# Splitting the third tile's output product over two slots of a hand-ordered attention stage

## The chip, the cores and the metric

The kernel runs on all 8 cores of one Trainium2 chip. Each core runs the same program on its own 512 tokens; the cores exchange nothing. The metric is the device time in microseconds of the slowest core. The engines are named as the profile names them: PE (TensorE), with PEld for its weight loads, DVE (VectorE), ACT (ScalarE), POOL (GpSimd) and SP (SyncE), which here only issues transfers.

## The reference

One transformer layer on `x` of shape (2, 2048, 512), in float32: windowed attention with rotary positions, and a mixture of experts behind it. Cut to what matters:

```python
x = x + layernorm(attention(layernorm(x)))
x = x + layernorm(ffn(layernorm(x)))
# attention: 16 heads of 32, 4 key/value heads; each query sees the 128 keys up to itself
# and 16 first ones
scores = einsum('bhqd,bhkd->bhqk', q_c, k_c) * scale
attn = softmax(where(allowed, scores, -inf))
y = einsum('bhqk,bhkd->bhqd', attn, v_c)
return y @ Wo + bo
# ffn: a shared expert and 8 experts (512 -> 128 -> 512, GELU), the two best of the 8 weighted
```

## The kernel before, in words

A core's 512 tokens are 4 tiles of 128. The attention of a tile is done in 4 chunks, one for each group of 4 heads, so there are 16 chunks (`CHUNKS`), and the order of the work is written out by hand in 16 slots, `for c in SLOTS`, once for each engine. Engines meet only at semaphores, and each engine takes its instructions in order.

The chain of one chunk `c`: PE computes scores (line 440), in two halves, the second of which waits until the exponentials of heads 2 and 3 of the chunk before have left the score banks; DVE adds the mask and takes the maxima (line 1101); ACT takes the exponentials (line 717); in the next slot PE transposes them in two groups (`pm`, line 449, and `pr`, line 453), and ACT (`pT_main`, line 668) and DVE (`pT_rest`, line 1092) empty the banks. Once the four chunks of a tile are through, PE turns the inverse sums (`inverse_transposes`, line 460) and multiplies with V (`values`, line 478) into bank y. DVE scales them to `yT` (line 1116), ACT copies the high part `yT_hi`, POOL forms the low part `yT_lo` (line 930).

Products are made in a 32-bit format of less precision, from high and low parts: three groups of four matmuls of 128x512 each, high with high (line 488), high with low of the weights (line 491), low with high (line 494). `out_product(t)` runs all twelve of tile `t`'s output product into bank y, and `OUT_SLOTS` says in which slot: 6, 11 and 15 for tiles 0, 1 and 2; tile 3 comes behind the slots. DVE adds the bias (`out_bias`, line 1124); variance, residual and the second layer norm follow, and `x2_transposes` (line 501), `x2_high` on ACT and `x2_low` on DVE (line 1149) bring the result into the form that the experts' products need.

`turns()` lists every use of a PSUM bank in PE's order and gives it a bank; `take` checks this order. `wait_full` waits until PE has completed a use, by one common count `t_full`, `wait_emptied` until its bank has been read.

In slot 15 PE does: the scores of chunk 15, the transposes of chunk 14, `out_product(2)`. Behind the slots: `x2_transposes(1)`, the transposes of chunk 15, `inverse_transposes(3)`, `values(3)`, the first half of `down(0)`, `out_product(3)`, `logits`, and so on. ACT does `y_high(2)` at the start of slot 14, ahead of the exponentials of chunk 14; in slot 15 the exponentials of chunk 15, `pT_main` of chunk 14 and the copies `down_high(2)` and `down_high(3)` (`wd_hi`); then `x2_high(1)` and `widen_inverses(3)`. DVE does `variance_x1(1)` in slot 14, then the maxima of chunk 15, `pT_rest` of chunk 14, `xn2_out(1)` (`xn`, line 1029), `out_bias(2)`, `inverses(3)`, `x2_low(1)`.

Of the kernel before, what the change touches and what calls it, by code (L numbers as in the profile page):

```python
# [63 lines left out]
SPLIT_ORDER = [K_PART, *range(Q_PART, PARTS), V_PART]  # L64
CHUNKS = TILES * REP
SLOTS = range(CHUNKS)
OUT_SLOTS = [6, 11, 15]


class Steps:  # L70
# [13 lines left out]
def turns():  # L84

    uses = [(("xT", 0), "t0"), (("xT", 1), "t1"), (("xT", 2), "t2"), (("k", 0), "s0"), (("xT", 3), "s2"),
            (("q_first", 0), "y"), (("q", 1), "t0")]
    late = {0: [("k", 1), ("q", 2)],
            1: [("q", 3)],
            2: [("vT", 0)],  # L90
            3: [("vm", 0), ("vr", 0)],
            4: [("xT", 4), ("xT", 5)],
            5: [("k", 2)],
            6: [("q", 4), ("out", 0)],
            7: [("q", 5)],
            8: [("q", 6)],
            9: [("q", 7)],
            10: [("vT", 1), ("x2T", 0)],
            11: [("out", 1)],
            12: [("vm", 1), ("vr", 1)],  # L100
            15: [("out", 2), ("x2T", 1)]}
    rotation = []
    for c in SLOTS:
        if c % REP == 1 and c > REP:
            rotation += [("inv", c // REP - 1)]
        if c:
            rotation += [("pm", c - 1), ("pr", c - 1)]
        rotation += late.get(c, [])
    rotation += [("pm", CHUNKS - 1), ("pr", CHUNKS - 1), ("inv", TILES - 1), ("x2T", TILES - 2)]
    i = 0  # L110
    for use in rotation:
        i += use not in IN_Y
        uses.append((use, "y" if use in IN_Y else f"t{i % T_BANKS}"))
    out_last = uses.index((("x2T", TILES - 2), uses[-1][1]))
    uses.insert(out_last, (("out", TILES - 1), "y"))
    uses.append((("x2T", TILES - 1), "y"))
    return uses
# [3 lines left out]

IN_Y = {("vr", 0), ("vr", 1), ("out", 0), ("out", 1), ("out", 2)}
TURNS = turns()
ORDER = [use for use, _ in TURNS]
BANK_OF = dict(TURNS)


def build(nc, ins, out):
# [5 lines left out]
    def sem(name):  # L134
        return keep.enter_context(nc.semaphore(name))

    with keep:
# [89 lines left out]
        ld_wd, ld_wu, ld_up, ld_pick, st_out = (sem(n) for n in ("ld_wd", "ld_wu", "ld_up", "ld_pick", "st_out"))  # L227
        w_hi_ready, w_lo_ready = sem("w_hi_ready"), [sem(f"w_lo_ready{m}") for m in range(PARTS)]
        wo_hi_ready, wo_lo_ready, pool_set, gate_hi, gate_lo = (sem(n) for n in ("wo_hi_ready", "wo_lo_ready", "pool_set", "gate_hi", "gate_lo"))
        t_full, s_full, y_full = sem("t_full"), sem("s_full"), sem("y_full")  # L230
        emptied = {name: sem(f"emptied_{name}") for name in dict.fromkeys(n for n, _ in ORDER) if name not in ("k", "q_first")}
        xn_ready = [sem(f"xn_ready{n}") for n in range(SETS)]
        xTh_ready, var_in, rs_in, shifted_in = (sem(n) for n in ("xTh_ready", "var_in", "rs_in", "shifted_in"))
# [19 lines left out]
        def psum_of(use):  # L253
            return banks[BANK_OF[use]]

        def wait_full(engine, use):
            engine.wait_ge(t_full, ORDER.index(use) + 1)

        def wait_emptied(engine, use):
            if use[0] == "k":  # L260
# [108 lines left out]
        def _(pe):  # L369
            used = []  # L370

            def take(*use):
                assert ORDER[len(used)] == use, (ORDER[len(used)], use)
                used.append(use)
                wait_bank(pe, use)
                return psum_of(use)

            def x_transposes(n):
                pe.wait_ge(xn_ready[n], 1)
                bank, rows = take("xT", n), rows_of(n)  # L380
                for c in range(KC):
                    last = nc.tensor.transpose(bank[:, c * rows:(c + 1) * rows], xn_rows(n)[:, c * P:(c + 1) * P], ident[0:rows, 0:rows])
                last.then_inc(t_full, 1)
# [16 lines left out]
            def keys(part):  # L400
                projection(("k", part), K_PART, K_COLS[part], K_SETS[part])

            def value_rows(group):
                projection(("vT", group), V_PART, GROUPS[group], GROUP_SETS[group])

            def queries(n):
                projection(("q", n) if n else ("q_first", 0), Q_PART + n % REP, Q_GROUPS[n // REP], GROUP_SETS[n // REP])
# [13 lines left out]
            def scores(c):  # L421
                t, r = divmod(c, REP)
                group = t // 2
                if r == 0:
                    pe.wait_ge(k_roped[min(t, 2)], 1)
                if c == 0:
                    pe.wait_ge(q_first, 1)
                    wait_emptied(pe, ("xT", 3))
                elif group or r:
                    pe.wait_ge(q_roped, group * REP + r)  # L430
                else:
                    pe.wait_ge(q_first, t + 1)
                for g in range(KV):
                    if c and g % 2 == 0:
                        pe.wait_ge(exp_done, (c - 1) * KV + g + 2)
                    head = slice(g * HD, (g + 1) * HD)
                    for h in range(2):
                        b = 2 * t + h
                        at = BLOCK_AT[b] - Q_GROUPS[group].start
                        last = nc.tensor.matmul(s_bank[g][h * HALF:(h + 1) * HALF, 0:WINDOW], qT[head, r, group, at:at + HALF],  # L440
                                                kT[head, WINDOW_AT[b]:WINDOW_AT[b] + WINDOW], start=True, stop=True,
                                                tile_position=(g * HD, h * HALF))
                    last.then_inc(s_full, 1)

            def p_transposes(c):
                pe.wait_ge(exp_done, (c + 1) * KV)
                bank = take("pm", c)
                for g in range(KV):
                    last = nc.tensor.transpose(bank[:, g * P:(g + 1) * P], probs[:, c % 2, g, 0:P], ident[:, :])  # L449
                last.then_inc(t_full, 1)  # L450
                bank = take("pr", c)
                for g in range(KV):
                    last = nc.tensor.transpose(bank[0:REST, g * P:(g + 1) * P], probs[:, c % 2, g, P:WINDOW], ident[:, :])  # L453
                last.then_inc(t_full, 1)

            def inverse_transposes(t):
                pe.wait_ge(inv_rows_ready, t + 1)
                bank = take("inv", t)
                for r in range(REP):
                    last = nc.tensor.transpose(bank[:, r * P:(r + 1) * P], inv_rows[:, r * KV:(r + 1) * KV, :].rearrange("p g d -> p (g d)"), ident[:, :])  # L460
                last.then_inc(t_full, 1)
# [18 lines left out]
                            if h and s:  # L480
                                last.then_inc(y_full, 1)

            def out_product(t):
                bank = take("out", t)
                pe.wait_ge(yh_ready, t + 1)
                pe.wait_ge(wo_hi_ready, len(HALVES))
                for r in range(REP):
                    nc.tensor.matmul(bank[:, :], yT_hi[:, r, :], wo_hi[:, r, :], start=(r == 0), stop=False)  # L488
                pe.wait_ge(wo_lo_ready, len(HALVES))
                for r in range(REP):  # L490
                    nc.tensor.matmul(bank[:, :], yT_hi[:, r, :], wo_lo[:, r, :], start=False, stop=False)  # L491
                pe.wait_ge(yl_ready, t + 1)
                for r in range(REP):
                    last = nc.tensor.matmul(bank[:, :], yT_lo[:, r, :], wo_hi[:, r, :], start=False, stop=(r == REP - 1))  # L494
                last.then_inc(t_full, 1)

            def x2_transposes(t):
                pe.wait_ge(xn2_ready, t + 1)
# [21 lines left out]
            for c in SLOTS:  # L520
                scores(c)
                if c % REP == 1 and c > REP:
                    inverse_transposes(c // REP - 1)
                    values(c // REP - 1)
                if c:
                    p_transposes(c - 1)
                if c == 0:
                    keys(1)
                if c < 2:
                    queries(c + 2)  # L530
                if c == 2:
                    value_rows(0)
                if c == 3:
                    value_transposes(0)
                if c == 4:
                    x_transposes(4)
                    x_transposes(5)
                if c == 5:
                    keys(2)
                if c in (6, 7, 8, 9):  # L540
                    queries(c - 2)
                if c == 10:
                    value_rows(1)
                    x2_transposes(0)
                if c in OUT_SLOTS:
                    out_product(OUT_SLOTS.index(c))
                if c == 12:
                    value_transposes(1)

# [57 lines left out]
            last = TILES - 1  # L607
# [2 lines left out]
            inverse_transposes(last)  # L610
            values(last)
            down(0, first_tiles)
            out_product(last)
            pe.wait_ge(gate_lo, 1)
            logits(0)
            logits(1)
# [16 lines left out]
            for e in range(UNITS - BUFS):  # L633
# [12 lines left out]
                for j in range(TILES):  # L646
                    last = up(e, j)
# [789 lines left out]
```

## Time and profile before

| what | value |
|---|---|
| time, median of 3 runs | 161.11 us (160.94 to 161.53) |
| time of the profiled execution | 160.06 us |
| its spans, cores 0 to 7 | 158.3, 157.1, 156.4, 157.6, 156.4, 157.1, 157.0, 158.1 us |
| its mean granted clocks, cores 0 to 7 | 0.984, 0.997, 0.994, 0.992, 0.991, 0.992, 0.997, 0.982 |
| PE busy on core 0 | 144.6 us, 91% of the span |
| DVE, ACT, POOL busy on core 0 | 66%, 56%, 42% |

A span runs from a core's first instruction to its last. The granted clock is the share of full speed that TensorE was given; 0.5 is 1.2 GHz, 1.0 is 2.4 GHz. The slices of the page are 40 equal parts of the span, here 3.96 us each.

### The profile page before, as it was taken

What the parts mean: (1) busy time and instruction counts of PE and PEld (TensorE: products, weight loads), DVE (VectorE), ACT (ScalarE), POOL (GpSimd) and SP (SyncE); (2) the same over time, 40 slices, a digit from 0 to 9 for tenths busy, and PEclk for the clock granted to TensorE, in tenths of its full rate; (3) what the DMA queues carried; (4) which work ended last, traced back from release to release, by engine and by line L of the source; (5) the groups of instructions that cost most, each with busy time, mean ns of one, the idle gap of its engine ahead of it and who ended that gap; (6) DMA issues with size and microseconds to landing.
All of it is one profiled execution on the core that took longest, in us unless ns stands there. A gap on an engine that the chain in (4) does not pass through costs nothing.

```text
span 158.3 us, 3194 instructions; the slowest of 8 cores (156.4 to 158.3 us)
## 1 busy us (share of the span) xinstructions
PE 144.6 (91%) x1146; PEld 116.8 (74%) x1146; DVE 104.7 (66%) x335; ACT 89.2 (56%) x237; POOL 66.4 (42%) x75
## 2 busy tenths in 40 slices
PE   6997978988999999998879899999999999999960
PEld 5765867855897758875558589899998888887840
DVE  2776699796548887669883675746855413358593
ACT  3246647989864776949993542023875245555141
POOL 0355598553294754501376141130482130551152
PEclk9999999999999999999987999999999999999997
DMA  4899991000000000599920000240000000000033
GB/s 149 130 251 197 279 330 56 0 2 4 4 0 0 0 4 4 130 414 289 298 71 0 0 0 4 66 133 6 0 0 0 0 0 0 0 4 0 0 129 136
DMA packets 4895, 12.24 MB, mean 77 GB/s; under 512 B 1024, under 2 KB 2048, under 8 KB 4496
## 3 DMA queue, kind: packets, MB, share of 16 engines
q1 hardware_dynamic: 4736, 11.51, 25.2%
q0 software_dynamic: 144, 0.52, 1.1%
q8 instruction: 9, 0.15, 0.4%
q14 instruction: 6, 0.05, 0.1%
HBM read 10.99 MB, written 1.05 MB: 76 GB/s over the span
## 4 chain that ended last, share of the span: by engine, by line
PE 65%; DVE 7%; POOL 7%; DMA 5%; ACT 5%; SPq 4%; issue 3%; POOLq 1%; DVEq 0%; ACTq 0%
PE t_bank L596 10%; PE s_bank L572 9%; DMA w_raw<-w_q 5%; PE s_bank L440 5%; PE y_bank L478 5%; PE t_bank L572 5%; PE t_bank L449 4%; PE t_bank L453 3%; PE y_bank L488 3%; ACT probs L717 3%; PE y_bank L596 3%; PE y_bank L491 3%; PE y_bank L494 2%; PE s_bank L554 2%; PE t_bank L391 2%
## 5 line engine op out<-in xcount | busy, mean ns | idle before, releaser
L717 ACT ACTIVATE probs<-s_bank,neg_max 128x208 f32<-128x208 f32 x64 | 27.4, 440 | 12.8 <-DVE neg_max L1101 9.1
L1101 DVE CUSTOM_DVE_ANT_0 s_bank<-s_bank,mask_sb 128x208 f32<-128x208 f32 x64 | 22.0, 407 | 4.3 <-PE s_bank L440 4.3
L990 POOL TENSOR_TENSOR wu_lo<-wu_raw,wu_hi 128x512 fp32r<-128x512 f32 x8 | 10.3, 1294 | 25.8 <-ACT wu_hi L668 17.2
L440 PE MATMUL s_bank<-kT,qT 32*64 32x208 f32 x256 | 12.9, 359 | 4.0 <-ACT probs L717 2.6
L717 ACT ACTIVATION_READ_ACCUMULATOR probs<-s_bank,neg_max 128x1 f32 x64 | 13.5, 211 | 0.0
L440 PEld LDWEIGHTS s_bank<-kT,qT 32*64 32x64 f32 x256 | 5.1, 129 | 9.2 <-ACT probs L717 3.8
L572 PE MATMUL s_bank<-x2T_hi,wd_hi 128*128 128x256 f32 (+1 forms) x36 | 11.7, 326 | 0.0
L1301 DVE TENSOR_TENSOR h_sb<-g_sb,s_bank 128x512 f32<-128x512 f32 x8 | 5.4, 684 | 9.4 <-PE s_bank L589 9.4
L572 PE MATMUL s_bank<-x2T_lo,wd_hi 128*128 128x256 f32 (+1 forms) x36 | 11.5, 319 | 0.0
L572 PE MATMUL s_bank<-x2T_hi,wd_lo 128*128 128x256 f32 (+1 forms) x36 | 11.5, 318 | 0.0
L1092 DVE COPY pT_rest<-t_bank 80x512 f32<-80x512 f32 x16 | 10.7, 670 | 0.9 <-PE t_bank L453 0.9
L596 PE MATMUL t_bank<-wu_hi,h_hi 128*128 128x512 f32 x27 | 10.6, 393 | 0.0
L596 PE MATMUL t_bank<-wu_hi,h_lo 128*128 128x512 f32 x27 | 10.6, 392 | 0.0
L596 PE MATMUL t_bank<-wu_lo,h_hi 128*128 128x512 f32 x27 | 10.6, 392 | 0.0
L449 PE MATMUL t_bank<-ident_sb,probs 128*128 128x128 f32 x64 | 10.5, 287 | 0.0
L449 PEld LDWEIGHTS t_bank<-ident_sb,probs 128*128 128x128 f32 x64 | 6.8, 141 | 4.9 <-issue 4.1
L453 PE MATMUL t_bank<-ident_sb,probs 128*80 128x128 f32 x64 | 10.1, 282 | 0.0
L668 ACT ACTIVATE pT_main<-t_bank 128x512 f32<-128x512 f32 x16 | 9.6, 601 | 0.2 <-PE t_bank L449 0.2
L507 PE MATMUL s_bank<-warm 128*128 128x512 f32 x22 | 8.4, 533 | 1.5 <-DVE warm L1216 1.5
L901 POOL TENSOR_TENSOR w_lo<-w_raw,w_hi 128x512 fp32r<-128x512 f32 x6 | 7.6, 1279 | 4.2 <-ACT w_hi L668 4.2
L1101 DVE DVE_READ_ACCUMULATOR2_ANT neg_max<- 128x1 f32 x64 | 9.1, 142 | 0.0
L843 ACT ACTIVATE g_sb<-s_bank,b_down_sb 128x512 f32<-128x512 f32 x6 | 4.0, 688 | 8.6 <-PE s_bank L572 8.6
(202 smaller groups left out, 404.8 us busy)
## 6 DMA issues: line engine op xcount, KB each, us to landing
wd_raw<-wd SPq DMA_DIRECT2D x1, 2304.0 KB, 10.1
wu_raw<-wu SPq DMA_DIRECT2D x1, 2304.0 KB, 16.7
w_raw<-w_q SPq DMA_DIRECT2D x4, 256.0 KB, 8.1
wo_raw_sb<-wo SPq DMA_DIRECT2D x1, 1024.0 KB, 11.0
x_all<-x_rows SPq DMA_DIRECT2D x3, 256.0 KB, 3.6
out_rows<-x_all SPq DMA_DIRECT2D x3, 256.0 KB, 2.1
cs_sb<-cs SPq DMA_DIRECT2D x2, 272.0 KB, 8.9
w_raw<-w_kv SPq DMA_DIRECT2D x2, 256.0 KB, 7.1
```

Source lines behind the costliest of these rows:

```text
L440: last = nc.tensor.matmul(s_bank[g][h * HALF:(h + 1) * HALF, 0:WINDOW], qT[head, r, group, at:at + HALF], kT[head, WINDOW_AT[b]:WINDOW_AT[ ...
L449: last = nc.tensor.transpose(bank[:, g * P:(g + 1) * P], probs[:, c % 2, g, 0:P], ident[:, :])
L453: last = nc.tensor.transpose(bank[0:REST, g * P:(g + 1) * P], probs[:, c % 2, g, P:WINDOW], ident[:, :])
L478: last = nc.tensor.matmul(y_rows[head, :, h * HALF:(h + 1) * HALF], v[0:keys_in, b, head], pT[0:keys_in, :, at:at + HALF], start=(s == 0), ...
L507: nc.tensor.matmul(s_bank[3][:, :], warm[:, 0:P], warm[:, :], start=True, stop=True)
L572: last = nc.tensor.matmul(down_bank(e)[:, cols], w[:, e % DOWN_BUFS, c, :], x[:, c, cols], start=(i == 0), stop=(i == 3 * KC - 1))
L596: last = nc.tensor.matmul(u_bank[j][:, :], h[:, e % BUFS, tok], w[:, e % BUFS, :], start=(e == 0 and n == 0), stop=(e == UNITS - 1 and n = ...
L668: return nc.scalar.activation(out, in_, ACT.Copy)
L717: nc.scalar.activation(probs[:, c % 2, g, :], s_bank[g][:, 0:WINDOW], ACT.Exp, bias=neg_max[:, c % 2, g:g + 1], scale=-1.0, accum_out=row_ ...
L990: nc.gpsimd.tensor_tensor(wu_lo[:, e % BUFS, :], wu_raw[:, e, :], wu_hi[:, e % BUFS, :].bitcast(F32), ALU.subtract).then_inc(wu_lo_ready, 1)
L1092: nc.vector.tensor_copy(pT_rest[0:REST, c % REP, :], psum_of(use)[0:REST, :]).then_inc(emptied["pr"], 1)
L1101: nc.vector.tensor_tensor_reduce(out=s_bank[g][:, 0:WINDOW], in0=s_bank[g][:, 0:WINDOW], in1=mask_sb[:, c // REP, :], scale=-SCALE, scalar ...
```

## The change

The third tile's product is cut in two: the eight products with `yT_hi` run in slot 14, the four with `yT_lo` in slot 15, between the transposes of chunk 14 and `x2_transposes(1)`. The other tiles' products stay whole and in their places. A completed output product is now counted by a semaphore of its own, `out_full`, and `t_full` counts the other uses.

```diff
-OUT_SLOTS = [6, 11, 15]
+OUT_HIGH, OUT_LOW = [6, 11, 14], [6, 11, 15]
...
-            15: [("out", 2), ("x2T", 1)]}
+            14: [("out", 2)],
+            15: [("x2T", 1)]}
...
         def wait_full(engine, use):
-            engine.wait_ge(t_full, ORDER.index(use) + 1)
+            if use[0] == "out":
+                engine.wait_ge(out_full, use[1] + 1)
+                return
+            engine.wait_ge(t_full, [u for u in ORDER if u[0] != "out"].index(use) + 1)
...
-            def out_product(t):
+            def out_high(t):
                 bank = take("out", t)
                 pe.wait_ge(yh_ready, t + 1)
                 pe.wait_ge(wo_hi_ready, len(HALVES))
...
+            def out_low(t):
+                bank = psum_of(("out", t))
                 pe.wait_ge(yl_ready, t + 1)
                 for r in range(REP):
                     last = nc.tensor.matmul(bank[:, :], yT_lo[:, r, :], wo_hi[:, r, :], start=False, stop=(r == REP - 1))
-                last.then_inc(t_full, 1)
+                last.then_inc(out_full, 1)
...
                 if c:
                     p_transposes(c - 1)
+                if c in OUT_LOW and c not in OUT_HIGH:
+                    out_low(OUT_LOW.index(c))
...
-                if c in OUT_SLOTS:
-                    out_product(OUT_SLOTS.index(c))
+                if c in OUT_HIGH:
+                    out_high(OUT_HIGH.index(c))
+                    if c in OUT_LOW:
+                        out_low(OUT_LOW.index(c))
...
-            out_product(last)
+            out_high(last)
+            out_low(last)
```

## Rows read from the trace of the kernel before

**Rows 1.** The page of core 0: clock in 40 slices; chain by engine.
```profile
PEclk9999999999999999999987999999999999999997
...
PE 65%; DVE 7%; POOL 7%; DMA 5%; ACT 5%; SPq 4%; issue 3%; POOLq 1%; DVEq 0%; ACTq 0%
```

**Rows 2.** Spans and mean granted clocks by core.
```profile
core 0: 158.3 us, clock 0.984
...
core 2: 156.4 us, clock 0.994
core 3: 157.6 us, clock 0.992
```

**Rows 3.** Stretch 80.5 to 84.0: PE busy, granted clock, DMA share, GB/s.
```profile
core 0: us, PE busy (x), PEclk, DMA share, GB/s
80.50:84.00 3.50, 3.42 (x20) 0.65 0.03 10
```

**Rows 4.** PE's instructions in order of time, core 2: start, us, engine, line.
```profile
76.68 0.61 PE L440 MATMUL s_bank<-kT,qT 32*64 32x208 f32 x16
77.22 0.66 PE L449 MATMUL t_bank<-ident_sb,probs 128*128 128x128 f32 x4
77.71 0.60 PE L453 MATMUL t_bank<-ident_sb,probs 128*80 128x128 f32 x4
79.00 0.58 PE L440 MATMUL s_bank<-kT,qT 32*64 32x208 f32 x8 [0.69 <-ACT probs L717]
80.23 0.58 PE L440 MATMUL s_bank<-kT,qT 32*64 32x208 f32 x8 [0.65 <-ACT probs L717]
80.74 0.65 PE L449 MATMUL t_bank<-ident_sb,probs 128*128 128x128 f32 x4
81.23 0.60 PE L453 MATMUL t_bank<-ident_sb,probs 128*80 128x128 f32 x4
81.58 1.18 PE L488 MATMUL y_bank<-wo_hi,yT_hi 128*128 128x512 f32 x4
82.60 1.08 PE L491 MATMUL y_bank<-wo_lo,yT_hi 128*128 128x512 f32 x4
...
84.43 0.60 PE L501 MATMUL t_bank<-ident_sb,xn 128*128 128x128 f32 x4
...
86.54 0.63 PE L460 MATMUL t_bank<-ident_sb,inv_rows 128*128 128x128 f32 x4 [0.63 <-DVE x2T_lo L1149]
```

**Rows 5.** PE's instructions in order of time, core 0.
```profile
77.04 0.61 PE L440 MATMUL s_bank<-kT,qT 32*64 32x208 f32 x16
...
88.48 0.63 PE L460 MATMUL t_bank<-ident_sb,inv_rows 128*128 128x128 f32 x4 [0.63 <-DVE x2T_lo L1149]
```

**Rows 6.** ACT's instructions in order of time, core 2.
```profile
76.84 0.62 ACT L668 ACTIVATE wd_hi<-wd_raw 128x512 fp32r<-128x512 f32 x1
77.36 0.62 ACT L668 ACTIVATE yT_hi<-yT 128x512 fp32r<-128x512 f32 x1
...
82.94 1.17 ACT L668 ACTIVATE wd_hi<-wd_raw 128x512 fp32r<-128x512 f32 x2
85.07 0.60 ACT L668 ACTIVATE x2T_hi<-t_bank 128x512 fp32r<-128x512 f32 x1 [0.96 <-PE t_bank L501]
```

**Rows 7.** ACT and PE on core 2, fourth tile's `yT_hi` and first product.
```profile
89.91 0.63 ACT L668 ACTIVATE yT_hi<-yT 128x512 fp32r<-128x512 f32 x1 [2.10 <-DVE yT L1116]
...
90.80 0.47 PE L488 MATMUL y_bank<-wo_hi,yT_hi 128*128 128x512 f32 x1
```

**Rows 8.** DVE's instructions in order of time, core 2: maxima of chunk 15, `xn`.
```profile
80.28 0.37 DVE L1101 CUSTOM_DVE_ANT_0 s_bank<-s_bank,mask_sb 128x208 f32<-128x208 f32 x1
...
82.47 0.53 DVE L1029 TENSOR_SCALAR xn<-x_all,mv_x,rs_x 128x512 f32<-128x512 f32 x1
```

**Rows 9.** PE and DVE on core 2, scores and maxima of chunk 11.
```profile
64.57 0.76 PE L440 MATMUL s_bank<-kT,qT 32*64 32x208 f32 x16
...
65.19 0.38 DVE L1101 CUSTOM_DVE_ANT_0 s_bank<-s_bank,mask_sb 128x208 f32<-128x208 f32 x1 [1.32 <-PE s_bank L440]
```

More of the change, by code:

```diff
@@ L229, in build @@
         wo_hi_ready, wo_lo_ready, pool_set, gate_hi, gate_lo = (sem(n) for n in ("wo_hi_ready", "wo_lo_ready", "pool_set", "gate_hi", "gate_lo"))
-        t_full, s_full, y_full = sem("t_full"), sem("s_full"), sem("y_full")
+        t_full, out_full, s_full, y_full = (sem(n) for n in ("t_full", "out_full", "s_full", "y_full"))
         emptied = {name: sem(f"emptied_{name}") for name in dict.fromkeys(n for n, _ in ORDER) if name not in ("k", "q_first")}
```

## The prediction, made before the change was run

> **What bounds the kernel now.** I read the page first, for the bound: PE holds 65% of the chain, and PEclk shows 8 and 7 instead of 9 in two slices of the middle, 79 to 87 us [rows 1]. That is where slots 14 and 15 lie, the place of the change, on the slowest core. So I looked at all cores. Core 0 takes 158.3 us at a mean clock of 0.984, core 2 156.4 us, core 3 157.6 us, both at over 0.99 [rows 2]; core 7 is like core 0 (158.1 us, 0.982, in the table of the profile). A view by stretches puts the loss in one place: from 80.5 to 84.0 us the granted clock averages 0.65 on core 0 [rows 3]; it had gone to half for most of it, 1.2 GHz instead of 2.4. I therefore work the change out on core 2, where nothing is disturbed, and treat the fall of the clock by itself.
>
> PE's own rows on core 2 show the stage [rows 4]. After the transposes of P of chunk 13 (the group that starts at 77.71) PE waits 0.69 us for exponentials of chunk 14, issues half of the scores of chunk 15, and waits 0.65 us again. Then it is the bound: transposes, twelve products of the third tile from 81.58 on, the x2T transposes at 84.43. Behind these the work goes through ACT (`x2T_hi`, at 85.07 after 0.96 us of idleness [rows 6]) and DVE (`x2T_lo`) to PE's inverse transposes at 86.54, and on to `values(3)`, the fourth tile's product and its layer norm. From the inverse transposes to the end all cores take the same time: 156.4 - 86.54 = 69.9 us on core 2, 158.3 - 88.48 = 69.8 us on core 0 [rows 2, 4, 5]. So what the change moves there, it moves at the end. The reader is to see that PE has 1.34 us of waiting in slot 14 and none in slot 15, and that ACT has 0.96 us in slot 15.
>
> **The change, part by part.**
>
> *Eight products with `yT_hi` go to slot 14.* Are their inputs there? ACT begins `yT_hi` at 77.36 [rows 6]; where PE waited for such a row, its first product came 90.80 - 89.91 = 0.89 us after ACT's start [rows 7], which makes 78.25. In slot 15 the products' row starts 81.58 - 81.23 = 0.35 us after that of the transposes before it [rows 4], so PE would be there at 77.71 + 0.35 = 78.06. It waits 0.2 us, in time that it had free. Bank y's waits (`vr`, `y_ready`) are those of `yT_hi` or older.
>
> The eight take 1.02 us (81.58 to 82.60) and 0.92 us (half of 82.60 to 84.43) [rows 4], 1.94 together, so they end at 78.25 + 1.94 = 80.19. PE is in order, and the scores of chunk 15 are queued behind them. Old: first half at 79.00, second at 80.23. New: first half at 80.19 and the second straight behind it, since the exponentials that released it at 80.23 are ready when it comes. The transposes of P of chunk 14 then start at 80.19 + 0.54 = 80.73, as before (76.68 to 77.22 is such a distance of 0.54, and the old start was 80.74). PE pays nothing for the eight.
>
> *What the late first half costs the others.* DVE takes the maxima of chunk 15 at 80.28 [rows 8], held until then by its own variance work and not by PE. Where it did wait for scores, it began 65.19 - 64.57 = 0.62 us after them [rows 9]. New start: 80.19 + 0.62 = 80.81, so 0.53 us later. ACT's exponentials of chunk 15 follow the maxima and shift by as much. Bounds: 0.3 us if the wait for `yT_hi` is shorter than I think (78.06 instead of 78.25), 0.7 us if the hand-over is slower. Queued behind them on ACT are `pT_main`, the other exponentials and two `wd_hi` copies, which end at 82.94 + 1.17 + 0.53 = 84.64 instead of 84.11 [rows 6]. Nothing else waits for those copies soon.
>
> *Four products with `yT_lo` in slot 15.* They start where the twelve did, at 81.6, and take 0.92 us; the x2T transposes could follow at 82.5 instead of 84.43. POOL has `yT_lo` in time: it begins it as soon as `yT_hi` and its first `wd_lo` are done, three microseconds ahead of this use. PE is 1.9 us ahead.
>
> *Who is late next.* The x2T transposes want `xn`, computed by DVE at 82.47 for 0.53 us [rows 8]. DVE's 0.53 us of delay are cut a little by a wait for PE that it had in between; I put the end of `xn` at 83.3 and the transposes at 83.4. They take 85.07 - 84.43 = 0.64 us until ACT can start, so PE would allow `x2T_hi` at 84.0. But ACT is busy until 84.64. ACT takes the place of PE as the bound. Rows of ACT in a row overlap by 0.1 us (76.84 + 0.62 = 77.46, the next starts at 77.36 [rows 6]), so `x2T_hi` starts at 84.54: 85.07 - 84.54 = **0.53 us** earlier. `x2T_lo` and the inverse transposes keep their distances, hence 86.0 for 86.54; the reciprocal and the bias addition on DVE, which now come at 83.2, are done by 84.1. Bounds of this gain: 0.96 + 0.1 - 0.7 = 0.36 us and 0.96 + 0.1 - 0.3 = 0.76 us. Of PE's 1.9 us most is worth nothing.
>
> *The rest of the edit.* `out_full`, the new counts of `t_full` and the place in the bank turns cost nothing: the uses of bank y keep their order, and the rotation of the t banks leaves them out. No DMA moves; SP's two large transfers are issued long before and ACT waits for neither in this stage.
>
> *The clock.* From the scores of chunk 14 to the inverse transposes core 0 took 88.48 - 77.04 = 11.44 us, core 2 86.54 - 76.68 = 9.86 us [rows 4, 5]: the fall cost 1.58 us. It came behind the two waits of 0.69 and 0.65 us. Yet six cores had the same waits and kept their clock, so a fall there is chance, at two in eight. The change fills both waits and opens others: PE is free from 82.5 to 83.4, and from the end of the last transposes of P (three groups of 0.5 us, until 84.9) to 86.0, 2.0 us where it was 0.6. I read this as: falls become rarer, as the products stand closer together, but not gone.
>
> The Trainium skill, "TensorE: Matmul & The Clock Gate", Part 4: PE-mode transpose, says that a transpose does not count as PE being busy as a product does. That speaks against the change, as behind the low products PE has only transposes until `values(3)`; by it the third rival below would hold, at 162.1 us. The trace has a like stretch in slots 14 and 15 of before, of transposes, waits and a few scores, and there the clock fell on two cores only.
>
> **The sum.** In the profiled execution 160.06 us stand beside a span of 158.3, so 1.76 us lie outside it. With no fall anywhere the slowest would be core 3: 157.6 - 0.53 + 1.76 = 158.8 us, 1.2 less than the profiled execution. The median of the runs shown is 161.11, 1.05 above it; a fall on core 3 would have given 157.6 + 1.58 + 1.76 = 160.94, the lowest of those runs. I take them as executions in which a late core lost its clock. After the change the chain is 0.53 us shorter; and if falls are rarer, the core hit is one of the several around 157.1 us and not the one at 157.6, which takes 0.5 us more: 161.11 - 0.53 - 0.5 = **160.1 us**.
>
> **Rivals.**
> 1. *No falls at all,* as the filled waits were their whole cause: 161.11 - 0.53 - 1.58 = 159.0 us. For it: the two falls came right behind these waits. Against it: the new idle time.
> 2. *Falls as often as before,* in the new gaps. Only the chain counts: 161.11 - 0.53 = 160.6 us.
> 3. *Slower: the clock falls behind the new gaps and stays down* through `values(3)`, the first `down` and the fourth tile's product, twice as long as before, on all cores: 1.58 us more, less 0.53: 162.1 us. It decides from an added loss of 1.3 us on. For it: the new gaps sum to more. Against it: on six cores the old ones did nothing.
> 4. *The gain is eaten.* The scores of chunk 15 come so late (`yT_hi` late, PE standing before it) that ACT loses 1.06 us or more instead of 0.53 and is as late as before: 161.1 us.
>
> **How the numbers follow.** Forecast 0.45, rival 1 0.12, rival 2 0.24, rival 3 0.08, rival 4 0.11. About 0.8 us (0.5%) is what can be told from no change. The forecast with its bounds (0.36 to 0.76 us of chain, 0.2 to 0.8 us from rarer falls) lies beyond that in five sixths of its weight, rival 1 wholly, rival 2 in a seventh: faster 0.38 + 0.12 + 0.03 = 0.53; slower 0.09, rival 3 and a little; the rest, 0.38, no difference. The range leaves out rival 3 and part of rivals 1 and 4: 159.1 to 161.0 us.
>
> **What would show it.** Right: the eight products directly behind slot 14's transposes of P, PE with no wait for exponentials before the scores of chunk 15, the maxima of chunk 15 about 0.5 us later measured from the scores of chunk 14, ACT with no idle time before `x2T_hi`, and 9.3 us instead of 9.86 from those scores to the inverse transposes on every core with a whole clock. Wrong: if ACT still idles before `x2T_hi`, the bound I put there is not one; if that distance is 9.8 us or more, rival 4 holds; if PEclk drops at 85 to 92 us on many cores, rival 3.

## The result, and the profile after

The changed kernel takes 159.84 us (median of 20 runs, 158.19 to 161.29) against 161.01 us for the kernel before (20 runs, 160.42 to 163.08). The medians of all 20 stand at 0.9927. The stated ratio is 0.9899, with a 95% interval of 0.9876 to 0.9922, faster by 1.0%; it uses fast executions alone and leaves out slow ones, among them four of the changed kernel (160.62 to 161.29 us), in each of which a core's clock had fallen. Run again with the second group of experiments, the changed kernel took 158.69 us and the kernel before 160.52, ratio 0.9897 (0.9859 to 0.9935).

The profiled execution after is not a typical one: it took 161.29 us because of a single core, number 4. The spans, to be read beside [rows 2]:

```profile
core 0: 156.0 us, clock 0.996
...
core 2: 156.3 us, clock 0.992
core 3: 156.3 us, clock 0.989
core 4: 159.5 us, clock 0.984
```

Core 2 took 156.4 us before and 156.3 after, which looks like nothing; but it came to the stage later this time (scores of chunk 14 at 77.05 instead of 76.68). So I read the stage itself. PE on core 2, the counterpart of [rows 4]:

```profile
77.05 0.61 PE L444 MATMUL s_bank<-kT,qT 32*64 32x208 f32 x16
77.59 0.66 PE L453 MATMUL t_bank<-ident_sb,probs 128*128 128x128 f32 x4
78.08 0.60 PE L457 MATMUL t_bank<-ident_sb,probs 128*80 128x128 f32 x4
78.61 1.16 PE L492 MATMUL y_bank<-wo_hi,yT_hi 128*128 128x512 f32 x4
79.60 1.07 PE L495 MATMUL y_bank<-wo_lo,yT_hi 128*128 128x512 f32 x4
80.60 0.61 PE L444 MATMUL s_bank<-kT,qT 32*64 32x208 f32 x16
...
81.99 1.18 PE L501 MATMUL y_bank<-wo_hi,yT_lo 128*128 128x512 f32 x4
83.71 0.66 PE L508 MATMUL t_bank<-ident_sb,xn 128*128 128x128 f32 x4 [0.54 <-DVE xn L1041]
...
86.41 0.63 PE L464 MATMUL t_bank<-ident_sb,inv_rows 128*128 128x128 f32 x4 [1.18 <-DVE x2T_lo L1161]
```

The two waits for exponentials are gone: the eight products stand in them, and the scores of chunk 15 are issued in one row of sixteen. In their place stand a wait of 0.54 us for `xn` and one of 1.18 us before the inverse transposes. ACT and DVE on core 2, the counterparts of [rows 6] and [rows 8]; the first fence is ACT's:

```profile
77.73 0.62 ACT L680 ACTIVATE yT_hi<-yT 128x512 fp32r<-128x512 f32 x1
...
81.75 0.43 ACT L729 ACTIVATE probs<-s_bank,neg_max 128x208 f32<-128x208 f32 x1 [0.69 <-DVE neg_max L1113]
...
83.88 1.17 ACT L680 ACTIVATE wd_hi<-wd_raw 128x512 fp32r<-128x512 f32 x2
84.92 0.62 ACT L680 ACTIVATE x2T_hi<-t_bank 128x512 fp32r<-128x512 f32 x1
```

```profile
81.22 0.38 DVE L1113 CUSTOM_DVE_ANT_0 s_bank<-s_bank,mask_sb 128x208 f32<-128x208 f32 x1 [0.48 <-PE s_bank L444]
...
83.12 0.54 DVE L1041 TENSOR_SCALAR xn<-x_all,mv_x,rs_x 128x512 f32<-128x512 f32 x1
```

ACT has no idle time before `x2T_hi` any more; its 0.69 us of idleness stand in front of the exponentials of chunk 15, whose maxima now wait for PE. From the scores of chunk 14 to the inverse transposes (86.41) it is 9.36 us; the eight cores lie between 9.35 and 9.37. Before it was 9.86 to 9.88 on the six cores with a whole clock, and 11.44 and 11.46 on cores 0 and 7.

What made core 4 slow lies elsewhere. The next fence has three stretches of core 4: behind the length of each stands PE's busy time, and before the two numbers of the DMA the granted clock. Below it is PE's row with the long wait:

```profile
14.00:17.80 3.80, 1.61 (x10) 1.39 (x11) 1.71 (x4) 2.48 (x5) 2.18 (x2) 1.00 1.05 339
17.90:21.30 3.40, 3.40 (x23) 3.15 (x29) 1.30 (x5) 0.39 (x2) 2.72 (x3) 0.50 1.01 299
21.30:24.00 2.70, 2.70 (x36) 2.40 (x28) 2.19 (x13) 2.34 (x9) 2.12 (x3) 1.00 0.85 309
```

```profile
16.08 0.77 PE L395 MATMUL y_bank<-xT_hi,w_hi 128*128 128x272 f32 x4 [2.57 <-ACT xT_hi L680]
```

PE stood idle for 2.57 us during the first projections (0.69 us on core 2), and ran at half clock from 17.9 to 21.3 us. In slots 14 and 15 core 4 was undisturbed (9.36 us).

Beside spans, every timed execution gives the mean granted clock of each core. In the profiles a core without a fall shows 0.988 or more, cores 0 and 7 of the profile before 0.984 and 0.982. So I count a core in one execution as fallen at 0.985 or less. This is rough: it misses a few (one profiled core with a fall shows 0.988), it says nothing of the place, and the mean also takes in that on most profiled cores, before and after, the clock is at half in the last one to four microseconds of the span. By this count the changed kernel had 14 falls in 160 cores' executions in the first comparison and 4 in 96 in the repeat; the 14 lie in ten of the 20 executions, whose median is 160.43 us, and the median of the other ten is 159.03. For the kernel before such counts exist beside the two groups of experiments, which ran on two chips: 71 in 184 and 50 in 136, 38% together, with at least one fallen core in each of the 40 executions.

### The profile page after: what moved, and what is told of

Same layout as the page of the kernel before. It is cut to its first block, busy times and chain, and to the rows that moved or that the text cites. A ratio compares the mean times of both kernels' runs of the same rounds, so it can differ in the third digit from the quotient of the medians.

```text
span 159.5 us, 3194 instructions; the slowest of 8 cores (156.0 to 159.5 us)
## 1 busy us (share of the span) xinstructions
PE 144.8 (91%) x1146; PEld 116.9 (73%) x1146; DVE 104.6 (66%) x335; ACT 89.2 (56%) x237; POOL 66.5 (42%) x75
## 4 chain that ended last, share of the span: by engine, by line
PE 67%; DVE 9%; ACT 6%; DMA 6%; issue 3%; POOL 3%; SPq 2%; POOLq 1%; DVEq 0%; ACTq 0%
PE t_bank L607 10%; PE s_bank L583 9%; DMA w_raw<-w_q 6%; PE s_bank L444 5%; PE y_bank L482 5%; PE t_bank L583 5%; ACT probs L729 4%; PE t_bank L453 4%; PE t_bank L395 3%; PE t_bank L401 3%; PE t_bank L398 3%; PE t_bank L457 3%; PE y_bank L607 3%; PE y_bank L492 3%; PE y_bank L495 2%
## 5 line engine op out<-in xcount | busy, mean ns | idle before, releaser
L514 PE MATMUL s_bank<-warm 128*128 128x512 f32 x22 | 8.9, 562 | 1.5 <-DVE warm L1228 1.5
L457 PE MATMUL t_bank<-ident_sb,probs 128*80 128x128 f32 x64 | 9.6, 272 | 0.0
```

The lines of the kernel that those rows point to most:

```text
L514: nc.tensor.matmul(s_bank[3][:, :], warm[:, 0:P], warm[:, :], start=True, stop=True)
```

## The experiments

The first four ran in one group on one chip, the other four in a second group on another, each compared with the kernel before on its own chip. "Distance" is the time from the scores of chunk 14 to the inverse transposes of the fourth tile.

| kernel | ratio (95%) | median, us | distance, us | falls |
|---|---|---|---|---|
| before, first and second group | 1 | 160.48, 160.52 | 9.86 to 9.88 (first profile) | 71 in 184, 50 in 136 |
| `e1_fill_waits` | 0.9941 (0.9904 to 0.9977) | 159.56 | 9.90 to 9.92, one core 10.15 | 4 in 96 |
| `e2_fill_new_gap` | 0.9919 (0.9888 to 0.9949) | 159.39 | 9.35 to 9.38 | 6 in 96 |
| `e3_copy_later` | 0.9884 (0.9839 to 0.9929) | 158.61 | 8.84 to 8.94 | 2 in 48 |
| `e4_four_and_eight` | 0.9881 (0.9841 to 0.9921) | 158.66 | 8.95 to 8.97 | 1 in 48 |
| `c0_after` | 0.9897 (0.9859 to 0.9935) | 158.69 | 9.35 to 9.38 | 4 in 96 |
| `e8_fill_transposes` | 0.9918 (0.9892 to 0.9944) | 159.20 | 9.87 to 9.88 | 1 in 56 |
| `e7_four_copy_later` | 0.9854 (0.9829 to 0.9879) | 157.92 | 8.95 to 8.97 | 0 in 40 |
| `e6_three_pieces_copy_later` | 0.9885 (0.9863 to 0.9907) | 158.60 | 9.29 to 9.32 | 0 in 48 |

### The fall term alone: `e1_fill_waits`

The kernel before, with eight products in slot 14 whose results the real ones overwrite:

```diff
+            def fill_y(t):
+                bank = psum_of(("out", t))
+                wait_bank(pe, ("out", t))
+                pe.wait_ge(yh_ready, t + 1)
+                pe.wait_ge(wo_hi_ready, len(HALVES))
+                for w in (wo_hi, wo_lo):
+                    for r in range(REP):
+                        nc.tensor.matmul(bank[:, :], yT_hi[:, r, :], w[:, r, :], start=True, stop=True)
...
+                if c == 14:
+                    fill_y(2)
                 if c in OUT_SLOTS:
                     out_product(OUT_SLOTS.index(c))
```

> The kernel before, whose third product stays whole in slot 15, with eight products more in slot 14 whose results are overwritten: they stand where the change puts its eight. Theory (two terms: a chain shorter by 0.5 us, and rarer falls of the clock because PE's waits in slot 14 are filled): the chain term is absent, 9.8 to 10.0 us from the scores of chunk 14 to the inverse transposes as before, but the fall term is there, so the time is 0.3 to 1.1 us below that of before, about 160.3. Rival (the clock falls as often with or without the filled waits, and the whole gain of the change came from the chain): no faster than before, 160.9 to 161.3.

It adds work and is faster: 0.9 us by the medians, ratio 0.9941. PE on its core 2:

```profile
77.40 0.61 PE L440 MATMUL s_bank<-kT,qT 32*64 32x208 f32 x16
...
78.96 1.16 PE L504 MATMUL y_bank<-wo_hi,yT_hi 128*128 128x512 f32 x4
79.95 1.07 PE L504 MATMUL y_bank<-wo_lo,yT_hi 128*128 128x512 f32 x4
80.95 0.61 PE L440 MATMUL s_bank<-kT,qT 32*64 32x208 f32 x16
...
82.34 1.18 PE L488 MATMUL y_bank<-wo_hi,yT_hi 128*128 128x512 f32 x4
...
87.31 0.63 PE L460 MATMUL t_bank<-ident_sb,inv_rows 128*128 128x128 f32 x4 [0.63 <-DVE x2T_lo L1160]
```

The distance is 9.91 us, that of before plus 0.04: nothing was won in the chain. One core of eight, number 5, shows 10.15 us; its clock was whole there, and the excess arises before the filling products, where one transpose of chunk 13 was issued 0.17 us late. Falls dropped from 39 in 100 to 4. So the fall term is real, and some 0.9 us large (0.4 to 1.5 by the interval). The rival, that the whole gain came from the chain, is out.

### Does a transpose do as well: `e8_fill_transposes`

The same kernel with sixteen transposes of the identity in place of the eight products:

```diff
-                for w in (wo_hi, wo_lo):
-                    for r in range(REP):
-                        nc.tensor.matmul(bank[:, :], yT_hi[:, r, :], w[:, r, :], start=True, stop=True)
+                for r in range(4 * REP):
+                    at = (r % REP) * P
+                    nc.tensor.transpose(bank[:, at:at + P], ident[:, :], ident[:, :])
```

> The kernel before with sixteen transposes of the identity (128x128, results overwritten) in slot 14, in place of the eight products of the first experiment; about the same 1.8 us of PE in the same two waits. Theory A (a transpose counts as work for the clock): falls as rare as with the products, 2 to 10 in 100, and 0.3 to 1.1 us less than before. Theory B (the skill's sentence that a transpose does not count as PE-busy as a product does): falls as frequent as before, 30 to 50 in 100, and no gain. Chain in both: 9.9 us from the scores of chunk 14 to the inverse transposes.

```profile
78.66 1.92 PE L503 MATMUL y_bank<-ident_sb 128*128 128x128 f32 x16
80.51 0.81 PE L440 MATMUL s_bank<-kT,qT 32*64 32x208 f32 x16
```

Falls: 1 in 56, ratio 0.9918, distance 9.88 us; the median is 1.3 us below that of before, where theory A said at most 1.1. That is theory A: with 1.9 us of transposes in these waits the clock stayed up as it did with 2 us of products. The Trainium skill, "TensorE: Matmul & The Clock Gate", Part 4: PE-mode transpose, says that a transpose does not count as PE being busy the way a product does. For these float32 transposes the measurement decides, and it does not agree. The third rival, which leaned on this sentence, loses its ground with it.

### Do the new waits make the clock fall: `e2_fill_new_gap`

The changed kernel, with four unused products in the 1.18 us before the inverse transposes:

```diff
             p_transposes(CHUNKS - 1)
+            keep_busy(4)
             inverse_transposes(last)
```

> The changed kernel with four unused 128x512 products behind the transposes of P of chunk 15, in the new wait of 1.2 us before the inverse transposes. Theory (what falls are left come from the new waits): the chain stays at 9.36 us, falls become rarer still, median 159.0 to 159.5. Rival (the falls that are left have other places, such as the one at 18 us in the profile after): as the changed kernel, 159.7 to 160.0. If the four products do not fit into the wait, the chain shows 9.5 us or more.

They fit: the wait on core 2 shrank from 1.18 us to 0.24, the distance stayed at 9.36.

```profile
84.49 1.19 PE L514 MATMUL s_bank<-warm 128*128 128x512 f32 x4
85.91 0.63 PE L464 MATMUL t_bank<-ident_sb,inv_rows 128*128 128x128 f32 x4 [0.24 <-DVE x2T_lo L1162]
```

The falls, 6 in 96, are no rarer than those of the changed kernel (4 in 96 and 14 in 160), and the ratio is no better (0.9919 against 0.9899 and 0.9897). The median, 159.39 us, lies in the theory's range, but it is of another chip than the changed kernel's and decides nothing. Its profile has one fall, on core 5; PE's row before it and the stretch at half clock:

```profile
15.10 0.77 PE L395 MATMUL y_bank<-xT_hi,w_hi 128*128 128x272 f32 x4 [1.61 <-ACT xT_hi L681]
```

```profile
16.00:19.40 3.40, 3.40 (x15) 3.40 (x16) 1.11 (x5) 1.25 (x2) 3.40 (x3) 0.50 1.07 318
```

That is the place of core 4 above. The profile of `e8_fill_transposes` has its only fall from 15.8 us, that of `e4_four_and_eight`, the one that the count misses, from 23.9 us; in the sixteen cores profiled with the changed kernel there is none in the third tile's stage, nor in the 56 cores profiled with the other experiments. The rival holds: what is left falls early, as far as profiles show the place. Each of the four early falls came behind a long wait of PE for an input, of 2.57, 1.61, 1.64 and 1.74 us; on the other 76 profiled cores no wait of PE between 9 and 26 us is longer than 1.43 us.

### The chain term: `e3_copy_later`

The changed kernel with ACT's copy `wd_hi` of unit 3 moved behind `x2T_hi`:

```diff
                 for e in DOWN_SLOTS.get(c, []):
-                    down_high(e)
+                    if e != 3:
+                        down_high(e)
...
             empty_p(CHUNKS - 1)
+            down_high(3)
             empty_inverses(last)
```

> The changed kernel with ACT's copy wd_hi of unit 3 moved behind pT_main of chunk 15. Theory (ACT took PE's place as the bound, and these copies stand before x2T_hi): x2T_hi comes 0.5 us earlier, when PE delivers the x2T transposes, and the distance from the scores of chunk 14 to the inverse transposes falls from 9.36 to 8.8 us; median 0.5 us below the changed kernel, about 159.3. Rival (the bound is DVE's xn or its maxima, and ACT only happens to be busy): 9.2 us or more and no gain. A second rival: the later copy makes POOL late with wd_lo and with rs_attn behind it, and the gain is lost at the fourth tile's residual.

ACT and PE on its core 2, whose scores of chunk 14 start at 77.41:

```profile
84.07 0.66 PE L508 MATMUL t_bank<-ident_sb,xn 128*128 128x128 f32 x4 [0.54 <-DVE xn L1043]
84.25 0.65 ACT L680 ACTIVATE wd_hi<-wd_raw 128x512 fp32r<-128x512 f32 x1
...
84.77 0.62 ACT L680 ACTIVATE x2T_hi<-t_bank 128x512 fp32r<-128x512 f32 x1
...
86.25 0.63 PE L464 MATMUL t_bank<-ident_sb,inv_rows 128*128 128x128 f32 x4 [0.66 <-DVE x2T_lo L1163]
```

`x2T_hi` comes 84.77 - 77.41 = 7.36 us after those scores, against 7.87 in the changed kernel: 0.51 us for one copy. The distance falls to 8.84 us (8.8 expected). So ACT was the bound, and the wait of PE before the inverse transposes was in part ACT's: 0.66 us of it are left, about as much as before the change (0.63). The late copy harmed nothing on POOL that reached the end: from the inverse transposes on the cores take 69.7 to 69.9 us, as before. In the medians the 0.5 us cannot be told with certainty: 0.9884 and 0.9897 have overlapping intervals.

### Where to cut: `e4_four_and_eight` and `e7_four_copy_later`

The high-by-low group of the third tile is a part of its own, `out_mid`, and runs in slot 15:

```diff
                 if c in OUT_LOW and c not in OUT_HIGH:
+                    out_mid(OUT_LOW.index(c))
                     out_low(OUT_LOW.index(c))
```

> The cut is put after four products instead of eight: four in slot 14, eight in slot 15. Theory: the scores of chunk 15 begin about 79.3 instead of 80.2 on core 2's scale of before, DVE's maxima are not late any more, ACT is free at 84.1, and x2T_hi comes when PE's transposes allow it, 0.9 us earlier than before; the distance from the scores of chunk 14 to the inverse transposes is 9.0 us (9.86 before, 9.36 with the change). The median depends on the falls: PE keeps a wait of some 0.6 us in slot 14, so if they count, 159.5 to 160.2. Rival (what PE gives away in slot 15 is what counts, so half as much moved gives half the gain): 9.6 us.

PE on its core 4, whose clock was whole (the scores of chunk 14 at 76.47):

```profile
78.03 1.17 PE L492 MATMUL y_bank<-wo_hi,yT_hi 128*128 128x512 f32 x4
79.12 0.58 PE L444 MATMUL s_bank<-kT,qT 32*64 32x208 f32 x8
80.02 0.58 PE L444 MATMUL s_bank<-kT,qT 32*64 32x208 f32 x8 [0.31 <-ACT probs L735]
...
83.32 0.60 PE L511 MATMUL t_bank<-ident_sb,xn 128*128 128x128 f32 x4
...
85.42 0.63 PE L464 MATMUL t_bank<-ident_sb,inv_rows 128*128 128x128 f32 x4 [0.63 <-DVE x2T_lo L1167]
```

Half as much is moved and nearly twice as much is won: 8.96 us, 0.9 less than before, where the change wins 0.5. The maxima of chunk 15 start at 80.07, 3.60 us after the scores of chunk 14, which is the value of before (80.28 - 76.68, [rows 4, 8]); in the changed kernel it is 81.22 - 77.05 = 4.17. One group fits beside DVE's variance work, two do not. Of the two waits 0.31 us is left (0.6 expected), and yet the count shows only 1 fall in 48; the median, 158.66 us, is below the 159.5 to 160.2 that were expected if this wait counted.

With the copy moved as well:

> Four products in slot 14 and eight in slot 15, and the copy wd_hi of unit 3 moved behind pT_main of chunk 15. Theory: there the maxima are not late and ACT is free just when PE delivers the x2T transposes, so the copy is no bound and moving it gains nothing: 8.95 us again from the scores of chunk 14 to the inverse transposes, while the same move gained 0.51 us behind eight products. Rival (the copy costs 0.5 us wherever it stands before x2T_hi): 8.5 us.

The distance is 8.95 us again. The same copy that cost 0.51 us behind eight products costs nothing behind four, as ACT is free when PE delivers: on core 4 it waits 0.58 us for PE before `x2T_hi`. Of all kernels this one was the fastest, 0.9854 (0.9829 to 0.9879), but it cannot be told from `e4_four_and_eight`; both have a chain 0.4 us shorter than the changed kernel's.

### Three pieces: `e6_three_pieces_copy_later`

Four products in each of three places, the second between the halves of the scores of chunk 15:

```diff
                 for g in range(KV):
+                    if c == 15 and g == 2:
+                        out_mid(2)
                     if c and g % 2 == 0:
                         pe.wait_ge(exp_done, (c - 1) * KV + g + 2)
```

> Three pieces: four products before the scores of chunk 15, four between their halves, in PE's second wait, four in slot 15, and the copy moved as before. Theory: the first maxima are on time, the third some 0.1 to 0.2 us late, xn ends at about 83.0 on core 2's scale of before; the x2T transposes wait for xn and not for PE, and x2T_hi comes 1.2 to 1.3 us earlier than before: 8.5 to 8.6 us from the scores of chunk 14 to the inverse transposes, and all three bounds (PE, ACT, DVE) are within 0.4 us of each other. Median 0.3 us below the version with four and eight. Rival (the second piece delays the second half of the scores, and the maxima of heads 2 and 3 with the exponentials behind them, by its whole 0.9 us): 8.9 us or more, no gain over four and eight.

Missed: 9.30 us, not 8.5 to 8.6, and the rival's "8.9 us or more" holds; the median is 0.7 us above `e7_four_copy_later`, not below it. PE, the third maximum and `xn` on core 2 (the scores of chunk 14 at 76.30):

```profile
78.96 0.58 PE L446 MATMUL s_bank<-kT,qT 32*64 32x208 f32 x8
...
79.47 1.20 PE L500 MATMUL y_bank<-wo_lo,yT_hi 128*128 128x512 f32 x4
...
80.59 0.58 PE L446 MATMUL s_bank<-kT,qT 32*64 32x208 f32 x8
...
81.21 0.38 DVE L1122 CUSTOM_DVE_ANT_0 s_bank<-s_bank,mask_sb 128x208 f32<-128x208 f32 x1 [0.55 <-PE s_bank L446]
...
82.84 0.54 DVE L1050 TENSOR_SCALAR xn<-x_all,mv_x,rs_x 128x512 f32<-128x512 f32 x1
...
83.43 0.66 PE L513 MATMUL t_bank<-ident_sb,xn 128*128 128x128 f32 x4 [0.30 <-DVE xn L1050]
```

I had taken 0.27 us for the eight scores, half of the 0.54 of sixteen, and 0.92 for the four products. From row to row the scores take 79.47 - 78.96 = 0.51. That is no price of this place: the eight scores of before, with transposes behind them, take 80.74 - 80.23 = 0.51 as well [rows 4]. Half a row of scores costs PE nearly as much as a whole one. The four products take 80.59 - 79.47 = 1.12 between scores and scores, 80.60 - 79.60 = 1.00 in the changed kernel, where only what follows them is scores, and 0.92 in the middle of the twelve. So the second half of the scores comes at 80.59 - 76.30 = 4.29 us instead of 3.55. DVE's third maximum and its copy `pT_rest` then wait for PE (0.55 and 0.26 us), and `xn`, queued behind both, starts 82.84 - 76.30 = 6.54 us after the scores of chunk 14; in the changed kernel, with a wait before the first maximum, it was 83.12 - 77.05 = 6.07. PE waits 0.30 us for `xn` and ACT then 0.38 us for PE: DVE is the bound here, not ACT.

### The changed kernel again: `c0_after`

> The changed kernel again, so that its falls and its time stand beside the others' on one chip. Theory: ratio to before 0.988 to 0.993; a mean granted clock of 0.985 or less in 5 to 12 of 100 executions of a core, against about 39 in 100 for the kernel before.

The ratio held. The falls, 4 in 96, are fewer than the 5 to 12 in 100 that I expected, and the 14 in 160 of the first comparison were within that.

## Why the prediction was right, and where it was not

The forecast of 160.1 us was 0.26 us above the measured 159.84, and the direction was right. The chain came out as worked out; that the sum came so close is in part luck, since its other term had the wrong size and the wrong reason, and in the repeat the gain was 1.83 us where 1.03 were forecast. Point by point:

**Inputs and start of the eight products:** right. Row to row, `yT_hi` to the first product took 78.61 - 77.73 = 0.88 us (0.89 taken), the eight 1.99 us (1.94 taken), and the transposes of P of chunk 14 start 4.09 us after the scores of chunk 14 (4.05 taken).

**Late maxima:** right, 0.57 us for 0.53.

**ACT takes PE's place:** right, and shown by `e3_copy_later`: without one copy 0.51 us come back. `x2T_hi` comes 7.87 us after the scores of chunk 14; before it was 85.07 - 76.68 = 8.39. That is 0.52 us, and 0.50 at the inverse transposes, for a forecast of 0.53. `xn` ends at 6.6 us, as taken (83.3 - 76.68).

**Falls:** right in direction, wrong in size and in part in reason. The forecast gave rarer falls 0.5 us, from one profile: a core would still fall in every execution, but one that stood at 157.1 us and not the one at 157.6. Instead, in half of the 20 executions no core fell by the count, where before one did in every execution of 40. Of the cores 38 in 100 fell before, and 4 to 9 in 100 after the change. `e1_fill_waits` puts the term at 0.9 us of median. For the changed kernel the whole difference less the chain's 0.5 is 0.7 us by the medians of the first comparison (161.01 - 159.84 = 1.17) and 1.3 by those of the repeat. So the step that failed is the term of 0.5 us for rarer falls: it measured 0.7 to 1.3 us, and the reason given for it did not hold.

**The new waits as a source of falls:** wrong. The working said that falls would be rarer but not gone, as PE is free for some two microseconds in new places. The waits came as foretold (0.54 and 1.18 us), but no profile shows a fall there and filling one changed nothing. The four early falls of the profiles begin between 15.8 and 23.9 us, each behind a wait of PE of 1.6 us or more. So rival 1, no falls at that place, was nearer in its mechanism than the forecast; its 159.0 us is the median of the ten executions without a counted fall (159.03). The whole median lies above it because the other ten have a fallen core, as far as profiles show at an early place that the rival had left out. In the repeat its gain of 2.1 us is nearly there (160.52 - 158.69 = 1.83).

**Rival 2** (falls as often) is out by the counts, **rival 3** by them and by the profiles, in which the clock stays whole between 85 and 92 us on all sixteen cores, **rival 4** by the distance of 9.36 us.

Open: why 1.34 us of waits among transposes and scores in slots 14 and 15 made the clock fall in about a third of all cases, while 1.7 us of waits among transposes in the changed kernel do not show up. The profiles cover sixteen cores of it, and the counts do not tell places, so rare falls there are not excluded. That the early falls come from the early waits is argued from four rows; it was not tried to fill these waits. There an input is late (`xT_hi` from ACT, once `qT` from POOL), not the order.

## What to carry to other kernels

When work is moved into another engine's slack, ask what is queued behind it there: here PE had 1.34 us to give, but only four products fitted before the scores that DVE wanted, and cutting at four won 0.9 us where cutting at eight won 0.5. Look for the next bound before counting the gain: one copy on ACT ate 0.5 us of this one, and with it moved the cut at eight has the shortest chain of all (8.84 us). And read falls of the clock from the per-core clocks of many executions, not from one profile: the maximum over eight cores turned a loss of 1.6 us on a third of the cores into a loss in every single execution. Short waits that cost nothing in the chain can be worth filling for this reason alone.

## What the runs showed of the hardware that was not expected

Adding eight unused products of 128x512 to PE's queue made the kernel faster by 0.6% (0.9941, 0.9904 to 0.9977), since the granted clock then stayed whole: cores at 0.985 or less went from 39 in 100 to 4. Float32 transposes did the same (0.9918, 1 in 56). Eight of the scores' small matmuls (32x208, each on 32 rows) took PE 0.51 us where sixteen took 0.54, whether transposes or products followed. Four 128x512 products took 0.92 us in the middle of a group of products, 1.00 with scores behind them, and 1.12 with scores on both sides.
